# Gathers in one unbroken row, turns of two couples, and a layer-1 sum that stays in a product tile

**Profile.** One profiled execution on the slowest core, in us unless ns is written; L12 is line 12 of the kernel. 1 busy time (PEld: TensorE's weight loads), 2 busy tenths in 40 slices (PEclk: granted clock), 3 DMA queues, 4 the chain that ended last, 5 costly groups with the idle time before them and its releaser, 6 DMA issues.

```text
span 440.0 us, 7213 instructions
## 1 busy us (share of the span) xinstructions
PE 337.8 (77%) x2152; PEld 163.5 (37%) x2152; DVE 260.0 (59%) x273; ACT 271.4 (62%) x2057; POOL 212.8 (48%) x214
## 2 busy tenths in 40 slices
PE   0369043998494876986989986978999799779967
PEld 0133021443241432433545553533444344336625
DVE  0033323786294663966996534475999798826740
ACT  1004134985686763978978147598999999937002
POOL 6666671468767474886310441344556356111400
PEclk9999765998889795998999998898999999969989
DMA  3233213743142340341002312541433333000000
GB/s 67 48 67 91 61 41 86 276 147 104 23 145 70 107 127 15 126 142 25 17 1 79 94 57 61 212 153 46 159 107 110 116 121 129 1 1 1 1 1 0
DMA packets 12937, 35.59 MB, mean 81 GB/s; under 512 B 4705, under 2 KB 5985, under 8 KB 11618
## 3 DMA queue, kind: packets, MB, share of 16 engines
q1 hardware_dynamic: 7778, 29.88, 20.6%
q0 software_dynamic: 5120, 5.25, 5.6%
HBM read 35.12 MB, written 0.00 MB: 80 GB/s over the span
## 4 chain that ended last, share of the span: by engine, by line
PE 44%; ACT 29%; issue 9%; another core or an unknown queue 6%; DVE 5%; POOL 4%; DMA 2%; DVEq 0%
ACT prod L683 27%; PE upsum L562 15%; PE zbank L514 7%; PE upsum L557 7%; PE abank L469 6%; DVE prod L647 4%; POOL emb L410 4%; PE abank L448 2%; DMA emb<-tbl,rows_id 2%; PE upsum L526 1%; ACT xT L662 1%; PE upsum L530 1%; PE abank L494 1%; DVE z L621 1%
## 5 line engine op out<-in xcount | busy, mean ns | idle before, releaser
L683 ACT ACTIVATE prod<-prod 128x64 f32<-128x64 f32 x992 | 237.7, 243 | 17.1 <-issue 15.2
L683 ACT ACTIVATION_READ_ACCUMULATOR prod<-prod 128x1 f32 x992 | 188.3, 190 | 14.8 <-issue 14.4
L410 POOL DMA_INDIRECT emb<-tbl,rows_id x160 | 151.4, 946 | 88.9 <-issue 41.3
L647 DVE TENSOR_TENSOR prod<-upsum,emb 128x1024 f32<-128x1024 f32 x112 | 132.8, 1218 | 83.7 <-remote 38.9
L562 PE MATMUL upsum<-w,xT 64*128 64x512 f32 x448 | 128.9, 674 | 20.9 <-ACT xT L662 11.3
L430 POOL TENSOR_TENSOR prod<-prod 128x512 f32<-128x512 f32 x48 | 60.7, 1271 | 113.5 <-DVE prod L647 112.0
L647 DVE TENSOR_TENSOR prod<-upsum,xT 128x1024 f32<-128x1024 f32 x68 | 81.2, 1218 | 48.3 <-PE upsum L557 18.2
L557 PE MATMUL upsum<-xT,w 64*128 64x256 f32 x544 | 78.3, 414 | 8.5 <-DVE prod L647 6.4
L557 PEld LDWEIGHTS upsum<-xT,w 64*128 64x128 f32 x544 | 53.2, 198 | 37.4 <-issue 20.7
L562 PEld LDWEIGHTS upsum<-w,xT 64*128 64x128 f32 x448 | 40.4, 202 | 70.3 <-DVE prod L647 28.7
L514 PE MATMUL zbank<-prod,sel 128*32 128x256 f32 x664 | 56.4, 407 | 7.0 <-issue 6.4
(11 more groups left out here) (46 smaller groups left out, 126.9 us busy)
## 6 DMA issues: line engine op xcount, KB each, us to landing
w<-W_top SPq DMA_DIRECT2D x2, 1792.0 KB
emb<-tbl,rows_id POOLq DMA_INDIRECT x160
w<-param SPq DMA_DIRECT2D x2, 1248.0 KB
w<-param SPq DMA_DIRECT2D x2, 1152.0 KB
w<-param SPq DMA_DIRECT2D x2, 1120.0 KB
w<-param SPq DMA_DIRECT2D x2, 1024.0 KB
w<-param SPq DMA_DIRECT2D x2, 992.0 KB
w<-param SPq DMA_DIRECT2D x2, 896.0 KB
```

The costliest lines, as they stand in the source:

```text
L410: pool.indirect_dma_start(emb[:, c, f, :], None, tables[f], bass.IndirectOffsetOnAxis(ap=rows_id[:, c, f:f + 1].bitcast(U32), axis=0),).th ...
L647: dve.tensor_tensor(to.rearrange("p (h q) -> p h q", h=2), t[:], f.broadcast_to([P, 2, BANK]), ALU.mult).then_inc(multiplied, 1)
L683: last = act.activation(ring[:, x * E:(x + 1) * E], ring[:, x * E:(x + 1) * E], ACT.Copy, accum_out=z_view(u)[:, x:x + 1])
```

**Starting point.**

| what | before |
|---|---|
| time, median of 3 | 441.95 us (441.22 to 443.02) |
| the profiled execution's own time | 441.76 us |
| its span in the trace | 440.0 us |
| TensorE (PE) busy | 337.8 us, 77% |
| VectorE (DVE) busy | 260.0 us, 59% |
| ScalarE (ACT) busy | 271.4 us, 62% |
| GpSimd (POOL) busy | 212.8 us, 48% |
| 160 indirect gathers (L410) | 151.4 us, 946 ns each; the last starts at 368.7 us |

**Task.**

```python
e = jnp.stack([tbl_0[ids[:, 0]], ..., tbl_39[ids[:, 39]]], axis=1)   # 512 x 40 x 64
p, q = e[:, rowidx], e[:, colidx]                                    # the 780 pairs i < j
z = jnp.einsum('bie,fie,bif->bi', p, L0_rec_param, q)
h = jnp.concatenate([z, dense_ctx], axis=1)                          # 512 x 796
h = jnp.maximum(h @ W_top1 + b_top1, 0.0)                            # 512
h = jnp.maximum(h @ W_top2 + b_top2, 0.0)                            # 256
y = h @ W_top3
```

**Change tried.** The first ten couples' gathers are issued without waits among them. All other gathers are spread by field, one couple to five units, from product count 6 on. From couple 12 of the first half on, two couples are turned together into the whole of `abank` and copied by one instruction. Uses of `abank` are placed three units apart where that can be. The second half's first layer is no longer done in parts: over the last 13 units its sums gather in one `upsum` tile, and the products take turns in the two others. A third spare room for `zT` is added, ScalarE gets no two reduction units in a row, and a small buffer that nothing reads is set to zero.

```diff
 TURN_BACK = 6
 TURNS_BACK = [0, 0, 0, 0, 0, 0, 0, 0, 2, 2, 4, 4]
-
-
-GATHER_FIRST, GATHER_AHEAD, GATHER_OTHER, GATHER_STEP = 10, 20, 22, 6
-
-NO_SCALAR = 12
-
-LATE_UNITS = 14
+PAIRED_FROM = 12
+
+GATHER_FIRST, GATHER_FROM, GATHER_STEP = 10, 6, 5
+
+APART, LAYER_STEP = 3, 4
+
+NO_SCALAR = 14
+
+LAST_UNITS = 13
 
 
 SHARES = [(0, 0.55, 0.35, 0.1, 0.0), (14, 0.42, 0.33, 0.0, 0.25)]
...
-                last = n == N // 2 - 1 and m + 8 > many - 4
+                last = n == N // 2 - 1 and (s == 1 or m + 8 > many - 4)
...
-                        may = [by for by, share in zip("SVH", at[1:]) if share > 0 and (by != "S" or len(units) < total - NO_SCALAR)]
+                        may = [by for by, share in zip("SVH", at[1:]) if share > 0 and (by != "S" or len(units) < total - NO_SCALAR and units[-1]["by"] != "S")]
...
-    def place(u, what, step=1):
-        while u in taken:
-            u += 1
-        taken.add(u)
-        bank_at.setdefault(min(u, NU), []).append(what)
-        return u + step
-
+    def place(u, what, step=APART, down=False):
+        apart = APART
+        at = u
+        while any(x in taken for x in range(at - apart + 1, at + apart)):
+            at += -1 if down else 1
+            if down and at < u - APART:
+                at, apart = u, apart - 1
+        taken.add(at)
+        bank_at.setdefault(min(at, NU), []).append(what)
+        return at + step
+
+
+    turn_of = {}
     for q in range(1, NQ):
-        n = stretches[q]["n"]
+        s, n = stretches[q]["s"], stretches[q]["n"]
         at = stretches[q]["first"]
-        back = TURNS_BACK[q] if q < len(TURNS_BACK) else TURN_BACK
-        at -= back
-        if n == 0 and stretches[q]["s"] == 1:
-            at = stretches[q + 1]["first"] - TURN_BACK - 2
-        if not back:
-
-            bank_at.setdefault(at, []).append(("x", stretches[q]["s"], n))
-            taken.add(at)
-        else:
-            place(at, ("x", stretches[q]["s"], n))
+        if s == 1 or n >= PAIRED_FROM:
+            if n % 2 == 0:
+                turn_of[(s, n)] = turn_of[(s, n + 1)] = ("xx", s, n)
+                place(min(at, stretches[q + 1]["first"] - 1) - TURN_BACK - (2 if s == 1 and n < 6 else 0), ("xx", s, n), down=True)
+            continue
+        turn_of[(s, n)] = ("x", s, n)
+        at -= TURNS_BACK[n]
+
+        bank_at.setdefault(at, []).append(("x", s, n))
+        taken.add(at)
+    turn_of[(0, 0)] = ("x", 0, 0)
...
+    LAST = NU - LAST_UNITS
+    take_at = {}
+    after = LAST + 1
+    for g in sorted(range(G[1]), key=lambda g: group_end(1, g) if g < counts[1][0] else max(u for u in bank_at if ("group", 1, g) in bank_at[u])):
+        if g != counts[1][0] - 1:
+            at = max(after, 2 + (group_end(1, g) if g < counts[1][0] else max(u for u in bank_at if ("group", 1, g) in bank_at[u])))
+            take_at.setdefault(min(at, NU), []).append(g)
+            after = at + 2
+    first_taken = take_at[min(take_at)][0]
+
+    def tile(u):
+        return upsum[u % U_TILES if u < LAST else (LAST + 1 + (u - LAST) % 2) % U_TILES]
+
+    def tile_before(u):
+        return u - U_TILES if u < LAST else u - 2
...
     gather_at = {}
-    for q in range(NQ):
-        s, n = stretches[q]["s"], stretches[q]["n"]
-        if s == 0 and n >= GATHER_FIRST or s == 1:
-            at = stretches[q]["first"] - GATHER_AHEAD
-            if s == 1 and n < GATHER_FIRST:
-                at = GATHER_OTHER + GATHER_STEP * n
-            assert at <= stretches[q]["first"] - GATHER_AHEAD
-            gather_at.setdefault(max(at, 0), []).append((s, n))
+    at = GATHER_FROM
+    for s, n in [(0, n) for n in range(GATHER_FIRST, NC)] + [(1, n) for n in range(NC)]:
+        for x in range(2):
+            gather_at.setdefault(at + x * GATHER_STEP // 2, []).append((s, 2 * n + x))
+        assert at + GATHER_STEP < [u for u in bank_at if turn_of[(s, n)] in bank_at[u]][0]
+        at += GATHER_STEP
 
     with ExitStack() as ctx:
         def sb(name, shape, dt=F32):
...
+        def h1_home(m):
+            return upsum[LAST % U_TILES][:, m // 2, m % 2 * PB:(m % 2 + 1) * PB]
...
+            def gather(s, f):
+                for c in range(s * PER, (s + 1) * PER):
+                    pool.indirect_dma_start(
+                        emb[:, c, f, :], None, tables[f],
+                        bass.IndirectOffsetOnAxis(ap=rows_id[:, c, f:f + 1].bitcast(U32), axis=0),
+                    ).then_inc(gathered[s][f // 2], 16)
 
             for n in range(GATHER_FIRST):
-                if n >= 2 and n % 2 == 0:
-
-                    pool.wait_ge(gathered[0][n - 1], 16 * 2 * PER)
-                gather(0, n)
+                gather(0, 2 * n)
+                gather(0, 2 * n + 1)
             for u in range(NU):
-                for s, n in gather_at.get(u, []):
-
-                    if u:
-                        pool.wait_ge(multiplied, u)
-                    gather(s, n)
+                for s, f in gather_at.get(u, []):
+
+                    pool.wait_ge(multiplied, u)
+                    gather(s, f)
                 if units[u]["by"] == "H":
 
                     pool.wait_ge(multiplied, u + 1)
...
-                pe.wait_ge(gathered[s][n], 16 * 2 * PER)
+            def turn_x(s, n, many):
+                for x in range(many):
+                    pe.wait_ge(gathered[s][n + x], 16 * 2 * PER)
                 take_abank()
-                for c in range(PER):
-                    last = pe.transpose(abank[:, c * P:(c + 1) * P],
-                                        emb[:, s * PER + c, 2 * n:2 * n + 2, :].rearrange("p i e -> p (i e)"), ident[:])
+                for x in range(many):
+                    for c in range(PER):
+                        last = pe.transpose(abank[:, x * PB + c * P:x * PB + (c + 1) * P],
+                                            emb[:, s * PER + c, 2 * (n + x):2 * (n + x) + 2, :].rearrange("p i e -> p (i e)"), ident[:])
                 last.then_inc(abank_full, 1)
 
...
@@ -464,15 +481,27 @@
                                         z[:, s * PER + c, at:at + rows_of(s, g)], ident[:])
                 last.then_inc(abank_full, 1)
 
-            def layer1(to, s, m, groups, start, stop):
-                for g in groups:
-                    last = pe.matmul(to, w1[0:rows_of(s, g), g, m * P:(m + 1) * P], zT[0:rows_of(s, g), room(s, g), :],
-                                     start=start and g == groups[0], stop=stop and g == groups[-1])
-                return last
+            def layer1(to, s, m, g, start, stop):
+                return pe.matmul(to, w1[0:rows_of(s, g), g, m * P:(m + 1) * P], zT[0:rows_of(s, g), room(s, g), :], start=start, stop=stop)
+
+            def take_group(g):
+                if g == first_taken:
+                    pe.wait_ge(w1_in, 32)
+
+                    pe.wait_ge(multiplied, LAST - U_TILES + 1)
+                if g < counts[1][0]:
+                    pe.wait_ge(zbank_free, zbank_count[(1, g)])
+                else:
+                    pe.wait_ge(abank_free, bank_count[("group", 1, g)])
+                for m in range(M1):
+
+                    last = layer1(h1_home(m), 1, m, g, g == first_taken and m % 2 == 0, g == counts[1][0] - 1 and m % 2 == 1)
+                    if g == counts[1][0] - 1 and m % 2 == 1:
+                        last.then_inc(l1_done, 1)
...
-            s = HALVES - 1
-            homes = [(abank[:, 0:PB], None)] + [(upsum[x % U_TILES][:, h, 0:PB], x) for x, h in ((NU - 3, 0), (NU - 3, 1), (NU - 2, 0))]
-
-            def lay_out(m):
-                to, x = homes[m]
-                if x is not None:
-
-                    pe.wait_ge(multiplied, x + 1)
-                pe.matmul(to, ident[:], h1[:, m, :], start=True, stop=False)
-
-            for g in in_the_end:
-                turn_group(s, g)
-            pe.wait_ge(abank_free, events[0])
             rest = [x for at in sorted(sum_at) if at >= NU for x in sum_at[at]]
             for x in rest[:-2]:
                 sum_unit(x)
-            for m in range(M1 - 1):
-                lay_out(m)
-            for x in rest[-2:-1]:
+            for g in take_at.get(NU, []):
+                take_group(g)
+            for x in rest[-2:]:
                 sum_unit(x)
-            lay_out(M1 - 1)
-            sum_unit(rest[-1])
-            pe.wait_ge(zbank_free, len(zbank_order))
-            for m in range(M1):
-                layer1(homes[m][0], s, m, late, False, True).then_inc(l1_done, 1)
-            last_tile = upsum[(NU - 1) % U_TILES]
+            take_group(counts[1][0] - 1)
+            last_tile = tile(NU - 1)
             for m in range(M1):
                 pe.wait_ge(h1_ready, m + 1)
...
+                if what == "xx":
+                    act.activation(xT[:, s, m:m + 2, :].rearrange("p m b -> p (m b)"), abank[:], ACT.Copy).then_inc(abank_free, 1)
                 if what == "group":
```

(103 more changed lines are left out.)

**Outcome.** The edit saved 14.5% of the run time.

The changed kernel takes 378.29 us (median of 10 runs, 376.56 to 379.87) beside 442.24 us before: ratio 0.8549, 95% interval 0.8526 to 0.8573. That is 64 us less, where 14 us less was forecast, and far outside the range. The profiled execution took 379.09 us, its span is 377.3 us.

What follows compares the result with a forecast made beforehand. It saw most time to be had in the first stage, where engines stand still during GpSimd's gathers. 441.95 - 10 - 3 - 1 - 3 = 425 us; taking 3 us off the gain for an unnamed releaser gave 428 us, range 416 to 439.

Steps and rivals of the forecast that it cites:

- First stage: Up to about 72 us, engines stand still during GpSimd's row of gathers; dropping four waits there saves net 10 us.
- the lost pauses: First stage: without pauses in the row, some three units less are done by its end, costing about 5 us.
- a row that ends sooner: First stage: the row of forty gathers ends near 53 us, the second stop near 57 not 72.4: 15 us back.
- the strongest way to the other side: First-row pauses let other engines go on; without them ten units are lost, not three: 448 us; slower given 0.07.
- Middle of the first half: From 140 to 180 us: gathers in twos, more thinly spread, hold up GpSimd's half sums less: some 3 us saved.
- Copies of two couples: ScalarE: copying two couples at once takes away fixed cost, saving about 1 us.
- Tail: Kernel's end: up to 5 us saved, some 2 us lost to two product tiles for 13 units; net 3 us.
- the new layer-1 sum: Tail: laying out partial sums (1.22 + 1.91 us) goes and the 2.76 us closing block halves, saving up to 5 us.

**Why the prediction was wrong.**

The main cause of the measured gain: in the kernel before, GpSimd issued gathers in rows of four to sixteen without a pause, and behind the start of a long row ScalarE and VectorE stop for microseconds, even where their operands are there; TensorE then waits for them, or goes on slowly. In the middle of the first half, with a row of twelve gathers from 154.82 to 169.50 us, the longest of these stops held VectorE for 10.36 us:

```profile
172.25 5.98 DVE L647 TENSOR_TENSOR prod<-upsum,emb 128x1024 f32<-128x1024 f32 x5 [10.36 <-remote]
```

The change breaks the rows after the first one into pairs with other work between; where nothing stood between them, pairs still ran together into rows of four, once six. The gather part alone, put into the kernel before, brought 25.4 us (441.64 to 416.27); the old gather schedule put back into the changed kernel cost 29.3 us (378.29 to 407.59); and with the changed kernel's pace kept but its gathers grouped into rows of eight, the time was 454.25 us, 76 us more. So the length of a row is enough to make such a loss at the same mean pace. How much of the 25 to 29 us is length and how much the thinner pace in the first half was not separated.

Point by point:

- **First stage, 10 us forecast, none found. This step failed.** The prediction saw that the engines stop while a row of gathers runs, and that couple 7's data had landed before its turn. It then priced the lost pauses at three units and 5 us, against 15 us for a row that ends sooner. In fact with no pause in the row only units 0 and 1 were done when it ended at 53 us, and not eight as before, and the stop lasted until 59.8 us, not 57: unit 8 was multiplied at 72.7 us, not 53.6. The 19.1 us came back by unit 24 (95.4 us, 93.9 before), because the kernel before had its own stop still ahead. The waits in the row were what let the others go on: with the old gather schedule put back unit 8 was multiplied at 53.1 us again. The prediction had named this as the strongest way to the other side, with ten units lost and 448 us; but the loss did not outlive the stage.
- **Middle of the first half, "some 3 us". This term was mis-sized, and it is the main one.** The prediction spoke of GpSimd's half sums being held up less, and did not carry the stops that it had read in the first stage on to the later rows, though the stop of 10.36 us above lies in the very window, 140 to 180 us, from which it read this term. Units 33 to 72 went from 83.3 to 57.6 us, 25.7 us less, and with the gather part alone to 66.6 us, 16.7 less. VectorE's wait there on a releaser that the profile can't name fell from 23.1 to 2.8 us. TensorE's granted clock went with it: 0.86 before and 1.00 after, with 62.19 and 51.61 us for nearly the same matmuls. The prediction had no term for the clock.
- **Copies of two couples, about 1 us.** With single turns put back the changed kernel took 385.05 us, 6.8 us more. The copying itself differs by only 2 us (28 copies of 0.37 us beside 14 of 0.59), so the size of the copies is about right. The rest may be the fewer hand-overs of the one bank, which is only argued: units 145 to 187 took 70.2 us with single turns and 60.2 without.
- **The spacing of the bank's uses was not priced at all.** With uses close together again the changed kernel took 388.41 us, 10.1 us more, and units 105 to 144 alone 12.7 us more. There the first half's layer steps and the turns share one bank that only ScalarE empties. The kernel before shows it in a wait of 3.55 us for a copy that stood behind two reduction units, 7.64 us of ScalarE, and a layer step of 5.99 us behind it at a granted clock of 0.53, where its twin at 1.00 took 3.27 us.
- **The rule for reduction units was not priced either.** Alone it brought 5.9 us (435.72 us).
- **Tail, net 3 us. The sum came out near, its terms did not.** After the last product 9.8 us pass instead of 18.0, 8.2 us less where up to 5 were forecast, and the last 12 units with two tiles took 27.6 us instead of 23.1, 4.5 more where 2 were forecast: net 3.7 us. Nor is the gain shown to be that of the new layer-1 sum, as the prediction had it: the rule for reduction units alone shortened the same stretch of the kernel before, from the end of unit 187 on, by 4.8 us (41.1 to 36.3), and the changed kernel needs 37.4. That the forecast fits here is in part luck.

The pieces measured one by one, two put into the kernel before and two taken out of the changed one, come to 25.4 + 5.9 + 6.8 + 10.1 = 48 us of the 64. The tail's 3.7 us are not added, as the rule for reduction units already has a share in them. The other 16 us were not isolated; the gather part was worth 4 us more in the changed kernel than in the one before, so some of it may be parts that help each other.

**What to carry to other kernels.**

If one engine feeds all others by issuing many gathers, put a few in a row and other work or a wait between. Here a thin, even schedule did it, with each gather issued well before its data was needed. When a stop is found in one stage of a trace, look for the same stop at every place where the same pattern occurs before sizing the gain. A buffer with a single slot that an in-order engine empties should be used seldom and wide, and not again before that engine has had time for the longest job that may stand ahead of the copy.

**What the runs showed of the hardware.**

- An indirect gather of 128 rows of 64 numbers keeps GpSimd 0.94 us and follows the one before after 0.30 us. In the first row of forty, ScalarE stood 24.17 us; in rows of eight the stops of VectorE were up to 5.9 us, and it went on at the latest some 3 us after the last gather's start. In the changed kernel, behind the first row, every stop of over 1.5 us of VectorE or ScalarE that the profile puts down to a releaser it can't name lies at a row of four or six gathers, none at a row of two: for VectorE one of 2.75 us at the row of six, for instance, and one of 1.96 us at a row of four.
- What exactly is held up stays open. In the run with rows of eight ScalarE began 5 us after the transposes that it copies had ended, so it is either the release between engines or the supply of instructions. In the kernel before TensorE went on, but slowly, in a row that ended at 169.50 us. Its timeline there:

```profile
163.43 0.39 PE L514 MATMUL zbank<-prod,sel 128*32 128x256 f32 x1 [1.02 <-issue]
164.84 1.35 PE L514 MATMUL zbank<-prod,sel 128*32 128x256 f32 x2 [1.02 <-issue]
166.97 0.59 PE L514 MATMUL zbank<-prod,sel 128*32 128x256 f32 x1 [0.78 <-issue]
168.43 0.58 PE L514 MATMUL zbank<-prod,sel 128*32 128x256 f32 x1 [0.88 <-issue]
```

Passes of one sum stand 0.78 to 1.02 us apart there, with nothing that the profile shows to wait for. The instruction queues' own transfers in the profile of the changed kernel (packets, MB, share of 16 engines):

```profile
q8 instruction: 17, 0.28, 0.3%
q14 instruction: 20, 0.16, 0.1%
```

The Trainium skill, page "Runtime: NRT & Kernel Launch", section "Instruction fetch mechanics", says that a sequencer fetches its instructions itself, by a DMA queue of its own in blocks of 16 KiB, and that this is mostly hidden. The trace agrees with the block on one queue, q8, 0.28 MB in 17 packets being 16 KB each; on the other, q14, 0.16 MB in 20 packets are 8 KB each. That the stops are fetches that came late is not borne out: in the kernel before no packet of either queue moved while VectorE stood from 161.89 to 172.25 us, and in the changed kernel none while VectorE stood from 42.63 to 59.64 us. No run changed the fetches, so this is a reading and not a test.
- TensorE's granted clock was lower where there were more stops. In units 33 to 72 of the run with rows of eight (window 123.20 to 200.90 us) it was 0.81, with 59.59 us for 372 matmul records; in the changed kernel 1.00, with 51.61 us for 370. Twins of a layer step took 3.27 us at 1.00 and, behind 3.55 us in which TensorE stood, 5.99 us at 0.53.
